# Entering stage and first attention in one block, and the order of the constants' loads

### What is the reference?

```python
xn = _layernorm(x, axis=-1)                      # x: (4, 1024, 128)
qkv = einsum('bsd,ed->bse', xn, w_qkv)           # 16 heads of 8
q, k = _apply_rope(q, cos, sin), _apply_rope(k, cos, sin)
scores = einsum('bhsd,bhtd->bhst', q, k) * 8 ** -0.5
out = einsum('bhst,bhtd->bhsd', softmax(scores), v)
...                                              # feed-forward, second layer
```

### What does the change do?

The two stages become one block: a `Stage` collects each engine's programs and runs them one after the other, entering first. The attention's fills (ones in K, zeros) go to the beginning of the block. The loads of the first unit are issued by SyncE and ScalarE right behind the stores of chunk 4 (the fifth chunk), once the stores of chunks 0 and 1 have landed. TensorE waits until the entering stage has left the PSUM banks before its first scores. The entering stage's SBUF is laid over that of the constants, and the attention's behind both. In each unit of the attention the constants are ordered behind the loads of the next unit, no longer behind the rows of maxima.

```diff
+class Stage:
+    ...
+    def run(self, nc):
+        with nc.Block() as block:
+            @block.sync
+            def _(sp):
+                for program in self.on_sync:
+                    program(sp)
+            ...
 def split_attention(...):
+    def first_gpsimd(pool):
+        fill_ones(nc.gpsimd.memset, 0, 1).then_inc(s_cleared, 1)
+        pool.wait_ge(s_cleared, 2)
+        ...
+    def first_vector(dve):
+        fill_ones(nc.vector.memset, 0, 0).then_inc(s_cleared, 1)
+        for r in range(2):
+            ins = fill_ones(nc.vector.memset, 1, r)
+        ins.then_inc(s_cleared_later, 1)
+    def first_sync(sp):
+        load(sp, 0, 0, 0)
+        load_values(sp, 0, 0)
+    def first_scalar(act):
+        act.wait_ge(s_cleared, 2)
+        load(act, 0, 0, 1)
...
                 load(sp, u + 1, 1 - s, 0)
                 load(sp, u + 1, 1 - s, 1)
                 sp.wait_ge(s_pv, 2 * GROUPS * u)
                 load_values(sp, u + 1, 1 - s)
+            constants.load(sp, u)
             rows(s, 1, TURNS * u + number("turn", 1, first, last) + 1)
             if not last:
                 rows(1 - s, 0, TURNS * u + number("turn", 0, first) + 1)
-            constants.load(sp, u)
...
-        load(sp, 0, 0, 0)
-        load_values(0, 0)
...
+        stage.banks_free(pe)
         pe.wait_ge(s_load[0], 16 * NL)
...
-            act.wait_ge(s_cleared, 2)
-            load(act, 0, 0, 1)
 def enter_phase(...):
+    def first_stored(eng):
+        for s in range(2):
+            eng.wait_ge(s_pout[s], 64 * OUTS)
+            eng.wait_ge(s_vout[s], 16 * OUTS)
+    def banks_free(pe):
+        pe.wait_ge(s_xt, CHUNKS)
+        pe.wait_ge(s_vrow, CHUNKS)
+        pe.wait_ge(s_t12, 3 * CHUNKS)
...
         def store_first(b, s):
             store_qk(sp, 0, b, s)
+            if 2 * b + s == CHUNKS // 2:
+                first_stored(sp)
+                stage.first_sync(sp)
...
         def store_second(b, s):
             store_qk(act, 1, b, s)
+            if 2 * b + s == CHUNKS // 2:
+                first_stored(act)
+                stage.first_scalar(act)
...
-        phase(enter_phase, ...)
-        phase(split_attention, ...)
+        def first(nc, sem, arena, bank):
+            mark, stage = arena.at, Stage()
+            arena.at = constants.begin
+            enter_phase(nc, stage, sem, arena, bank, ...)
+            arena.at = max(arena.at, mark)
+            split_attention(nc, stage, sem, arena, bank, ...)
+            stage.run(nc)
+            arena.at = mark
+        phase(first)
```

More of the change, by code:

```diff
@@ L68, in later, with __init__, sync, gpsimd @@
     return not isinstance(turn, int) or turn > than
+class Stage:
+    def __init__(self):
+        self.on_sync, self.on_gpsimd, self.on_tensor, self.on_scalar, self.on_vector = [], [], [], [], []
+    def sync(self, program):
+        self.on_sync.append(program)
+    def gpsimd(self, program):
+        self.on_gpsimd.append(program)
+    def tensor(self, program):
+        self.on_tensor.append(program)
+    def scalar(self, program):
+        self.on_scalar.append(program)
+    def vector(self, program):
+        self.on_vector.append(program)
+    def run(self, nc):
[4 more added lines that the diff above has]
+                    program(sp)
+            @block.gpsimd
+            def _(pool):
+                for program in self.on_gpsimd:
+                    program(pool)
+            @block.tensor
+            def _(pe):
+                for program in self.on_tensor:
+                    program(pe)
+            @block.scalar
+            def _(act):
+                for program in self.on_scalar:
+                    program(act)
+            @block.vector
+            def _(dve):
+                for program in self.on_vector:
+                    program(dve)
 class Chain:
@@ L89, with split_attention @@
 PAIR_OF_ONES = float(np.array([0x3F803F80], np.uint32).view(np.float32)[0])
-def split_attention(nc, sem, arena, bank, identb, identf, qk_rows, v_rows, out_rows, constants):
+def split_attention(nc, stage, sem, arena, bank, identb, identf, qk_rows, v_rows, out_rows, constants):
     name, heads, hd = "A", 4, 8
@@ L472, in split_attention, with load, fill_ones @@
-    arena.at = mark
+    def load(eng, u, s, which):
+        for r in range(2):
+            for at, count in RUNS:
+                part = 6 - count if which else 0
+                src = qk_rows[bass.ds(u, 1), r, part:part + count, :, :, :, :]
+                rows = slice(RT * r + hd * at, RT * r + hd * (at + count))
+                eng.dma_start((Q, K)[which][s][rows], src.rearrange("a n d x h t -> (a n d) x h t"))\
+                    .then_inc(s_load[s], 16)
+    def fill_ones(memset, s, r):
+        rows = K[s][RT * r + RT // 2:RT * (r + 1)].rearrange("p a b t -> p (a b t)").bitcast(F32)
+        return memset(rows, PAIR_OF_ONES)
@@ new lines, in first_sync, with _, negate, both @@
+    def first_sync(sp):
[4 more added lines that the diff above has]
+        load(act, 0, 0, 1)
+    stage.first_gpsimd, stage.first_vector = first_gpsimd, first_vector
+    stage.first_sync, stage.first_scalar = first_sync, first_scalar
+    @stage.gpsimd
+    def _(pool):
+        def negate(j, half, done):
+            pool.wait_ge(s_jobdone, done)
+            nc.gpsimd.tensor_tensor(rest[:, 0, :], zeros, rowmax[half], ALU.subtract).then_inc(s_split, 1)
+            pool.wait_ge(s_split, 5 * j + 1)
+            nc.gpsimd.tensor_tensor(maxparts[:, 0, :], rest[:, 0, :], zeros, ALU.subtract).then_inc(s_split, 1)
+            pool.wait_ge(s_split, 5 * j + 2)
+            nc.gpsimd.tensor_tensor(rest[:, 1, :], rest[:, 0, :], maxparts[:, 0, :], ALU.subtract).then_inc(s_split, 1)
+            pool.wait_ge(s_split, 5 * j + 3)
+            nc.gpsimd.tensor_tensor(maxparts[:, 1, :], rest[:, 1, :], zeros, ALU.subtract).then_inc(s_split, 1)
+            pool.wait_ge(s_split, 5 * j + 4)
+            nc.gpsimd.tensor_tensor(rest[:, 2, :], rest[:, 1, :], maxparts[:, 1, :], ALU.subtract).then_inc(s_split, 1)
+            pool.wait_ge(s_split, 5 * j + 5)
+            nc.gpsimd.tensor_tensor(maxparts[:, 2, :], rest[:, 2, :], zeros, ALU.subtract).then_inc(s_parts, 1)
+        def both(u):
+            for half in range(2):
+                if later(u):
+                    pool.wait_ge(s_st, TURNS * (u - 1) + number("turn", 1 - half) + 1)
+                elif half:
+                    pool.wait_ge(s_st, 1)
+                negate(2 * u + half, half, WIDE * u + HT * (half + 1))
+        both(0)
+        for v in range(UNITS - 1):
+            both(v + 1)
+            pool.wait_ge(s_parts, 2 * v + 4)
+            constants.prepare(pool, v)
@@ new lines, in _, with rows, unit @@
+    @stage.sync
+    def _(sp):
+        def rows(s, half, done):
+            sp.wait_ge(s_exp, done)
+            for m in range(MR):
+                for r in range(2):
+                    at = RT * r + KP + m
+                    from_ = HT * m + HT // 2 * r
+                    sp.dma_start(Q[s][at:at + 1, half, :, :].rearrange("p h (t q) -> p (h t) q", q=P),
+                                 maxrows[half][from_:from_ + HT // 2, :]).then_inc(s_rows[s][half], 16)
+        def unit(u, s, first=False, last=False):
+            if not last:
+                sp.wait_ge(s_exp, TURNS * u)
+                load(sp, u + 1, 1 - s, 0)
+                load(sp, u + 1, 1 - s, 1)
+                sp.wait_ge(s_pv, 2 * GROUPS * u)
+                load_values(sp, u + 1, 1 - s)
+            constants.load(sp, u)
+            rows(s, 1, TURNS * u + number("turn", 1, first, last) + 1)
+            if not last:
+                rows(1 - s, 0, TURNS * u + number("turn", 0, first) + 1)
+        rows(0, 0, 1)
+        sp.wait_ge(s_cleared_later, 1)
+        unit(0, 0, first=True)
+        for i in range(UNITS // 2 - 1):
+            unit(2 * i + 1, 1)
+            unit(2 * i + 2, 0)
+        unit(UNITS - 1, 1, last=True)
+        sp.wait_ge(s_rows[1][1], 16 * ROWS * (UNITS // 2))
+        constants.loaded(sp)
@@ new lines, in _, with max_scores, max_transpose, outputs @@
+    @stage.tensor
+    def _(pe):
+        def max_scores(u, s, k, keys):
+            half, h, t = place(k)
+            r, hp = divmod(h, 2)
+            if keys == 0 and (later(u) or k >= 2):
+                pe.wait_ge(s_jobdone, WIDE * u + (k - 1))
+            ins = nc.tensor.matmul(wide(k)[:, CW * keys:CW * (keys + 1)],
+                                   Q[s][RT * r:RT * r + KP, half, hp, P * t:P * (t + 1)],
+                                   K[s][RT * r:RT * r + KP, keys, hp, :], start=True, stop=True)
+            if keys:
+                ins.then_inc(s_job, 1)
+        def max_transpose(u, half, e):
+            pe.wait_ge(s_parts, 2 * u + half + 1)
+            nc.tensor.transpose(stbank(e)[:, 0:P // 2].bitcast(BF16), maxall, identb).then_inc(s_st, 1)
+        def outputs(u, half, e):
+            pe.wait_ge(s_acc, 2 * u + half + 1)
+            for t in range(CT):
```

(285 more changed lines are left out.)

419 lines of the change are left out of this document (34 added, 385 removed).

### What does the profiler show before the change?

One profiled execution on the slowest core, in us unless ns is written; L12 is line 12 of the kernel. 1 busy time (PEld: TensorE's weight loads), 2 busy tenths in 40 slices (PEclk: granted clock), 3 DMA queues, 4 the chain that ended last, 5 costly groups with the idle time before them and its releaser, 6 DMA issues. The chain is left out here.

```text
span 2494.4 us, 50988 instructions
## 1 busy us (share of the span) xinstructions
PE 2226.1 (89%) x19444; PEld 1005.9 (40%) x19444; DVE 1618.3 (65%) x2380; ACT 1467.3 (59%) x2939; POOL 747.9 (30%) x888
## 2 busy tenths in 40 slices
PE   4469999999999799997799996775999999999997
PEld 2212222222222477774477774443323222623224
DVE  5578889999996577755477774443675555155542
ACT  1228889999999577762277773253344444444443
POOL 2200011110000688852488881200111232022302
PEclk8759999999999899998899998988899999999998
DMA  4612311110110122212122222268211121422102
GB/s 135 179 55 57 90 27 48 26 47 26 46 41 5 36 56 57 55 45 77 43 56 57 57 53 56 72 193 227 89 49 52 36 67 56 122 61 64 39 26 68
DMA packets 202739, 165.43 MB, mean 66 GB/s; under 512 B 55495, under 2 KB 173185, under 8 KB 202369
## 3 DMA queue, kind: packets, MB, share of 16 engines
q1 hardware_dynamic: 196537, 153.91, 23.0%
q0 software_dynamic: 2048, 4.20, 0.7%
q10 hardware_dynamic: 3912, 4.07, 0.6%
HBM read 89.87 MB, written 54.53 MB: 58 GB/s over the span
## 5 line engine op out<-in xcount | busy, mean ns | idle before, releaser
L437 DVE TENSOR_REDUCE arena<-banks 128x1 f32<-128x1024 f32 x512 | 590.9, 1216 | 51.9 <-PE banks L290 51.3
L386 ACT ACTIVATE arena<-banks 128x512 f32<-128x512 f32 x1024 | 552.7, 598 | 57.5 <-PE banks L313 48.3
L799 DVE TENSOR_REDUCE arena<-banks 128x1 f32<-128x1024 f32 x256 | 312.9, 1224 | 275.6 <-PE banks L655 273.2
L775 ACT ACTIVATE arena<-banks 128x512 f32<-128x512 f32 x512 | 277.9, 594 | 357.2 <-PE banks L691 357.2
L290 PE MATMUL banks<-arena 48*128 48x512 bf16 x1024 | 327.7, 400 | 48.3 <-DMA arena<-qk 30.6
L325 PE MATMUL banks<-arena 128*32 128x256 f32 x4096 | 332.3, 397 | 13.3 <-ACT arena L402 13.3
L313 PE MATMUL banks<-arena 51*128 51x512 bf16 x1024 | 321.4, 389 | 3.0 <-DMA arena<-arena 3.0
L655 PE MATMUL banks<-arena 32*128 32x512 f32 x1024 | 294.9, 666 | 18.1 <-DMA arena<-qk 16.2
L684 PE MATMUL banks<-arena 32*128 32x512 f32 x1024 | 298.1, 643 | 0.8 <-DVE arena L2357 0.8
L701 PE MATMUL banks<-arena 128*64 128x512 f32 x1024 | 275.7, 617 | 0.0
L1279 POOL TENSOR_TENSOR arena<-arena 128x16 f32<-128x16 f32 x64 | 186.4, 2913 | 51.7 <-DVE arena L1484 50.6
(11 more groups left out here) (221 smaller groups left out, 3504.0 us busy)
## 6 DMA issues: line engine op xcount, KB each, us to landing
arena<-arena SPq DMA_DIRECT2D x128, 132.0 KB, 2.6
v<-arena SPq DMA_DIRECT2D x64, 256.0 KB, 3.4
arena<-v SPq DMA_DIRECT2D x32, 512.0 KB, 3.8
arena<-qk SPq DMA_DIRECT2D x62, 256.0 KB, 4.7
qk<-arena SPq DMA_DIRECT2D x64, 128.0 KB, 2.4
stream<-arena SPq DMA_DIRECT2D x24, 256.0 KB, 2.3
arena<-qk SPq DMA_DIRECT2D x62, 96.0 KB
arena<-in_L_attn_x SPq DMA_DIRECT2D x16, 256.0 KB, 4.0
```

The source lines that it names most:

```text
L386: nc.scalar.activation(probs[:, which % RING, :], stbank(e), ACT.Exp, scale=scale).then_inc(s_exp, 1)
L437: nc.vector.tensor_reduce(rowmax[half][:, at:at + 1], wide(k), AX.X, ALU.max).then_inc(s_jobdone, 1)
L775: nc.scalar.activation(probs[:, n % RING, :], stbank(n), ACT.Exp, scale=scale).then_inc(s_exp, 1)
L799: nc.vector.tensor_reduce(rowmax[half][:, h, t:t + 1], wide(n), AX.X, ALU.max).then_inc(s_jobdone, 1)
```

### How long did it take before?

| | before |
|---|---|
| time, median of 3 | 2498.03 us (2496.15 to 2499.47) |
| the profiled execution, its time / its span | 2496.33 us / 2494.4 us |
| TensorE busy | 2226.1 us (89%) |
| VectorE busy | 1618.3 us (65%) |
| ScalarE busy | 1467.3 us (59%) |
| row maxima of the first attention (L437), VectorE | 512 of 1216 ns, 590.9 us |
| exponentials of the first attention (L386), ScalarE | 1024 of 598 ns |
| HBM traffic, mean over the span | 58 GB/s |

### What was expected?

The prediction took two bounds: the entering stage's VectorE chain with the attention starting from nothing behind it, and constants ordered ahead of the next unit's loads. 2498 - 18.5 - 7.5 = 2472 us, between 2463 and 2483.

### Did it help?

Faster: a run takes 1.6% less time than it did.

| | before | after |
|---|---|---|
| time, median of 4 | 2498.41 us (2496.15 to 2499.47) | 2457.36 us (2456.70 to 2459.22) |
| ratio, with its 95% interval | | 0.9838 (0.9821 to 0.9855) |
| the profiled execution, its time / its span | 2496.33 / 2494.4 us | 2459.22 / 2457.3 us |
| VectorE ends the entering stage | 120.1 us | 123.6 us |
| first row maximum of the attention | 142.0 us | 123.6 us |

What follows compares the result with a forecast made beforehand.

Steps and rivals of the forecast that it cites:

- VectorE loses 21.9 us between its last entering operation and its first maximum: Seam between entering stage and attention: VectorE ends at 120.1 us, the barrier holds loads until 132.23, first maximum at 142.01.
- the change would give 18.5 us of it back: Seam: without the barrier and with loads issued behind chunk 5, maxima start right behind the last entering operation; 18.5 us gained.
- the loads in the middle of the stage would end it 3.5 us later: Entering stage: 2.2 us of load issue on SyncE, as much on ScalarE, precede awaited stores; VectorE ends 3.5 us later.
- the attention's fills are free at the start: Start of the block: the three fills move to where VectorE waits for weights anyway; no cost was put on them.
- the PSUM banks are free before VectorE is: Seam: PSUM banks are free some microseconds before VectorE, so the first maxima should follow its last entering operation directly.
- the rows of maxima would pay a little for standing behind up to 2 MB of constants: Attention units: rows of maxima queue behind up to 2 MB of constants, with about 12 us before they are needed.
- the constants' place is worth 7.5 us: Attention units: ordering the next unit's loads before the constants mostly removes TensorE's 8.1 us of waits; estimated gain 7.5 us.

### Why was the prediction right at the seam and too small for the constants?

The main cause of the measured outcome is two gains of like size that add up. At the seam between the entering stage and the attention the first row maximum starts 18.4 us sooner (123.6 us instead of 142.0). In the attention the constants no longer stand ahead of the next unit's loads, and its units 1 to 4 (a unit is four heads of one batch element, 16 in all) are 21.7 us shorter. With the two stages in one block but the constants left where they were, the kernel took 2478.35 us, 19.6 less than the 2497.91 of the kernel before beside it; with only the constants moved it took 2476.51, 21.4 less. The sum is 41.0 us, what the whole change gave (2498.41 to 2457.36).

- That VectorE loses 21.9 us between its last entering operation and its first maximum, and that the change would give 18.5 us of it back: right. The first maximum came 18.4 us sooner. (21.9 less 3.5 is 18.4; the forecast wrote 18.5.)
- That the loads in the middle of the stage would end it 3.5 us later: the net number came true, 123.6 against 120.1 us, but partly by luck. With the same loads behind the last chunk the stage ended at 117.6 us, so their own price is 6.0 us. The changed kernel was 2.7 us ahead of the kernel before at 90 us, before the loads were issued, and the forecast had no term for that. (The old stage ends between 119.3 and 120.4 us in five traces, so each of these differences is good to about 1 us.) The early loads earn their price: late, the kernel took 2469.56 us, 12.2 more.
- That the attention's fills are free at the start: right. The entering stage's first operation on VectorE starts at 13.70 us, before the change at 13.65. That the PSUM banks are free before VectorE is: right, the first scores ran at 111.4 us.
- That the rows of maxima would pay a little for standing behind up to 2 MB of constants: wrong, but this made the sum too small by 0.6 us at most (8.1 us of waits, 7.5 forecast). TensorE waited 3.0 us for them before, 2.1 with only the constants moved, and 2.4 with the whole change.
- That the constants' place is worth 7.5 us: this is the step that failed, by its size. It measured 21.4 us. The forecast had the evidence, 45.1 us from one unit's loads to the next where VectorE needs 38.9, but priced the change by TensorE's wait alone, and only by the two waits up to 300 us, 8.1 us. The whole attention had four, 12.8 us. And a wait was not the whole cost of a stall. TensorE's granted clock was 1.00 before each stall and then fell to 0.50, from 2.4 to 1.2 GHz, for some 3 to 7 us; in that time the work for two exponentials took 1.98 us where it takes 1.11 at the full clock. With extra matmuls that bridged the stalls whole, while the loads came hardly sooner, the clock stayed at 1.00 and units 1 to 4 took 9 us less in all. So 12.8 us of waits and 9 us of low clock make up 21.8, against the 21.7 by which the four units are shorter in the changed kernel.

The Trainium skill, page TensorE: Matmul & The Clock Gate, section Part 1: The HAM clock gate, gives the clock of an array that has been idle as 1.2 GHz and that of a busy one as 2.4; the trace agrees: in windows of 1 us around the stalls the granted clock is 0.50 or 1.00, but for those in which it changes.

One stall had a cause of its own. In unit 4 the constants ahead of the loads were only some 230 KB, yet TensorE waited 3.4 us and the unit took 45.4 us. One of the two transfers has 113 partitions. While it ran, the DMA share was 0.07 of the 16 engines, about one of them, at 22 GB/s, and the twelve loads behind it took 7.88 us to issue. With that one transfer cut into 112 partitions and 1 the loads took 4.55 us to issue, the unit 39.3 us, and the kernel 2490.08 us against 2496.62.

The Trainium skill, page DMA: Bandwidth & Descriptors, section Why a DMA increments its semaphore by 16 and not by 1, says that a transfer uses the largest number of engines up to 16 that divides its slowest dimension, which is 1 for 113 and 16 for 112. The traces agree as far as they show it: 0.07 of the 16 engines is about one, and with 112 rows and 1 no such stretch is left.

What stays open: why the low clock's end lies where it does after each stall, and what put the changed kernel ahead in the entering stage before the early loads. The fills at the start and the new places in SBUF came with the one block in every run, so neither was measured alone.

### What carries over to other kernels?

Price a stall of TensorE by the length of the whole stretch against an undisturbed one, not by its wait: here four waits of 12.8 us cost 21.7, and the row that showed it (45.1 us from one unit's loads to the next, where the pace-setting engine needs 38.9) lay beside the wait. Order what is needed first, first: bulk loads that nobody waits for belong behind the loads of the next unit, and a few rows of maxima behind them may cost nothing. At a seam between stages, ask when the next stage's first loads could be issued, more than what the barrier itself takes.

### What did the hardware show that was not expected?

- The clock fell behind short pauses, for which the forecast had no term. In unit 3 of the kernel before TensorE stood for 1.3 us and ran at 0.50 behind it. With 18, 14, 5 and 13 extra matmuls in the stalls of units 1 to 4, the clock was 0.50 behind the pauses of 0.88, 1.23 and 1.03 us that were left, and 1.00 behind the one of 0.45 us in unit 3. With 22, 19, 6 and 17 no pause was left, and it stayed at 1.00 in all four units.
- One transfer of 113 KB in 113 rows ran at 22 GB/s and held up the loads behind it; with 112 rows and 1 about the same place in the unit ran at 143 to 210 GB/s, most of it the next loads.
- Extra work on TensorE that computes nothing made the kernel 0.49% faster (2486.37 us against 2498.28), as it ran where TensorE would have waited and kept the clock at 1.00. Taking the stalls away is worth more still: with only the constants moved, 21.4 us.
